# Cross attention: projections, pooled sum and output's small products on 32-column tiles of TensorE

### Which function is being tuned?

```python
xq = _layernorm(result, ln2_g, ln2_b)
xs = _layernorm(src, ln2_g, ln2_b)          # src: (32, 1500, 128)
kv = xs @ ed_wkv                            # (128, 256): keys and values
k2, v2 = (_heads(t) for t in jnp.split(kv, 2, axis=-1))
q2 = _heads(xq @ ed_wq)
wei2 = jnp.einsum('bhtd,bhjd->bhtj', q2, k2) * scale
wei2 = jax.nn.softmax(wei2, axis=-1)
ed_out = _merge(jnp.einsum('bhtj,bhjd->bhtd', wei2, v2)) @ ed_wproj + ed_bproj
...
pooled = rms_norm(mem_out.mean(axis=1), mem_pool_norm_w)   # second block; mem_out is the context
```

### Which lines change?

The helper `by_columns` writes a product as up to four matmuls of 32 columns of the stationary operand each, on four column tiles of the array. The key pieces, the value products, the pooled sum and output's two turns go through it. Output's first turn is a product with the identity, two wide pieces of 112 columns instead of four of 56; its rows stand two heads' halves apart (112 rows), VectorE masks them with `own_rows`, and the turn back is a product with `fold`, which adds the two halves. The transpose of `neg_max` in step 9 moves ahead of the fillers.

```diff
@@ constants
+    fold = (p[:, None] % T == np.arange(T)[None]).astype(np.float32)
+    fold[2 * T:] = 0
+    own_rows = (p[:, None] // T == np.arange(2)[None]).astype(np.float32)
@@ buffers
-            o_rec = sb2("o_rec", [T, 16])
-            o_rows = sb2("o_rows", [T, C])
+            o_rec = sb2("o_rec", [2 * T, 8])
+            o_rows = sb2("o_rows", [2 * T, C])
@@ -832,6 +837,14 @@
                 def _(pe):
                     pe.wait_ge(cleared, 3)
 
+                    def by_columns(out, lhsT, rhs):
+
+                        for c in range(0, out.shape[0], 32):
+                            e = min(c + 32, out.shape[0])
+                            last = nc.tensor.matmul(out[c:e], lhsT[:, c:e], rhs, start=True, stop=True,
+                                                    tile_position=(0, c), skip_group_check=True)
+                        return last
+
                     def pv(d, k, r, wait):
 
                         wait("probs_ready", d, k + 1)
@@ -864,8 +877,8 @@
                                 if u == 2:
                                     wait("k_read", d, 1)
                             lo, hi = KEYS_CUT[u][part], KEYS_CUT[u][part + 1]
-                            last = nc.tensor.matmul(ring_of(b + d - 2, u)[:, lo:hi], w_kv[:, 0:128],
-                                                    xs_t[:, 500 * u + lo:500 * u + hi], start=True, stop=True)
+                            last = by_columns(ring_of(b + d - 2, u)[:, lo:hi], w_kv[:, 0:128],
+                                              xs_t[:, 500 * u + lo:500 * u + hi])
                             if part == 1:
                                 last.then_inc(Q["k_done"], 1)
 
@@ -929,6 +942,13 @@
                                 wait("shift_in", 0, 32)
                                 wait("probs_ready", 0, 0)
                                 scores(b, r, s)
+                            if has(1) and s == NEG:
+                                wait("neg_ready", 1, 1)
+                                if has(-1):
+                                    wait("on_ready", -1, 1)
+                                else:
+                                    wait("pooled", 3, 1)
+                                nc.tensor.transpose(misc[0:8, 0:2 * T], neg_max[:], ident[0:2 * T, 0:2 * T]).then_inc(Q["neg_t_done"], 1)
                             for u, part in pieces(KEYS, b, s) if has(2) else ():
                                 key_piece(b, u, part, 2)
                             for u, k in VALUES.get(s, ()) if has(2) else ():
@@ -936,9 +956,9 @@
                                     wait("k_read", 2, u + 2)
                                 elif k == 0:
                                     wait("values_ready", 2, 1)
-                                last = nc.tensor.matmul(ring_of(b, 3 + u)[:, 128 * k:128 * k + 128],
-                                                        xs_t[:, 4 * KEY * u + KEY * k:4 * KEY * u + KEY * k + KEY],
-                                                        w_kv[:, 128:256], start=True, stop=True)
+                                last = by_columns(ring_of(b, 3 + u)[:, 128 * k:128 * k + 128],
+                                                  xs_t[:, 4 * KEY * u + KEY * k:4 * KEY * u + KEY * k + KEY],
+                                                  w_kv[:, 128:256])
                                 if k == 3:
                                     last.then_inc(Q["v_done"], 1)
                             for u in turns(b, s) if has(3) else ():
@@ -964,28 +984,20 @@
                                 if has(3):
                                     wait("pooled", 3, 1)
                                 alone(pe)
-                                for e in range(4):
-                                    last = nc.tensor.transpose(misc[0:T, 128 * e:128 * e + 128],
-                                                               o_wide[:, T * e:T * e + T], ident)
+                                for e in range(2):
+                                    last = by_columns(misc[0:2 * T, 128 * e:128 * e + 128],
+                                                      o_wide[:, 2 * T * e:2 * T * e + 2 * T], ident)
                                 last.then_inc(Q["o_t_done"], 1)
                             if has(-1) and s == O_BACK:
                                 wait("o_rows_ready", -1, 1)
                                 alone(pe)
-                                nc.tensor.transpose(misc[:, 0:T], o_rows[:], ident[0:T, 0:T]).then_inc(Q["o_rows_t_done"], 1)
-                            if has(1) and s == NEG:
-                                wait("neg_ready", 1, 1)
-                                if has(-1):
-                                    wait("on_ready", -1, 1)
-                                else:
-                                    wait("pooled", 3, 1)
-                                nc.tensor.transpose(misc[0:8, 0:2 * T], neg_max[:], ident[0:2 * T, 0:2 * T]).then_inc(Q["neg_t_done"], 1)
+                                by_columns(misc[:, 0:T], o_rows[:], fold[0:2 * T, :]).then_inc(Q["o_rows_t_done"], 1)
                             if has(4) and s == SUM:
                                 wait("sums_ready", 4, 1)
                                 wait("pooled", 3, 1)
                                 if has(1):
                                     wait("shift_ready", 1, 1)
-                                nc.tensor.matmul(misc[:, 0:1], sums[:, KT // 2 + b % 2, :], ones[:], start=True, stop=True
-                                                 ).then_inc(Q["pool_done"], 1)
+                                by_columns(misc[:, 0:1], sums[:, KT // 2 + b % 2, :], ones[:]).then_inc(Q["pool_done"], 1)
                     steps(emit)
 
                 @block.scalar
@@ -1145,14 +1157,14 @@
                                 keep_best(UNITS[s], d)
                             if has(-1) and s == O_ROWS:
                                 wait("o_t_done", -1, 1)
-                                t4 = misc[0:T, :].rearrange("p (e h q r) -> p e h q r", e=2, h=2, q=4)
-                                rec = o_rec[:].rearrange("p (e h q) -> p e h q", e=2, h=2)
-                                o_link(nc.vector.reciprocal(o_rec[:], misc[0:T, :].rearrange("p (n r) -> p n r", r=32)[:, :, 16]))
-                                rows = o_rows[:].rearrange("p (e q h d) -> p e q h d", e=2, q=4, h=2)
+                                t3 = misc[0:2 * T, 0:256].rearrange("p (n r) -> p n r", r=32)
+                                o_link(nc.vector.reciprocal(o_rec[:], t3[:, :, 16]))
+                                rows = o_rows[:].rearrange("p (n h d) -> p n h d", h=2, d=D0)
                                 for h in range(2):
-                                    ins = nc.vector.tensor_tensor(rows[:, :, :, h, :], t4[:, :, h, :, 8 * h:8 * h + 8],
-                                                                  rec[:, :, h, :].unsqueeze(3).broadcast_to([T, 2, 4, 8]),
-                                                                  ALU.mult)
+                                    ins = nc.vector.scalar_tensor_tensor(rows[:, :, h, :], t3[:, :, D0 * h:D0 * h + D0],
+                                                                         own_rows[0:2 * T, h:h + 1],
+                                                                         o_rec[:].unsqueeze(2).broadcast_to([2 * T, 8, D0]),
+                                                                         ALU.mult, ALU.mult)
                                 ins.then_inc(Q["o_rows_ready"], 1)
                             if has(-1) and s == O_KEEP:
                                 wait("o_rows_t_done", -1, 1)
```

More of the change, by code:

```diff
@@ L58, in constants @@
     valid = (p < J - (KT - 1) * KEY).astype(np.float32)[:, None]
-    table = np.concatenate([ident, own_head, own_in_pair, own_half, causal0, causal1, cos, sin, valid], 1)
+    fold = (p[:, None] % T == np.arange(T)[None]).astype(np.float32)
+    fold[2 * T:] = 0
+    own_rows = (p[:, None] // T == np.arange(2)[None]).astype(np.float32)
+    table = np.concatenate([ident, own_head, own_in_pair, own_half, causal0, causal1, cos, sin, valid, fold, own_rows], 1)
     return np.ascontiguousarray(table.astype(np.float32))
-CONST_WIDTH = 128 + 8 + 2 + 2 + 64 + NK1 + 64 + 64 + 1
+CONST_WIDTH = 128 + 8 + 2 + 2 + 64 + NK1 + 64 + 64 + 1 + T + 2
 def program(nc, dram):
@@ L94, in program @@
         valid = const[:, at:at + 1]; at += 1
+        fold = const[:, at:at + T]; at += T
+        own_rows = const[:, at:at + 2]; at += 2
         w_projx = sb("w_projx", [128, C])
```

### Where does the old version spend its time?

One profiled execution on the slowest core, in us unless ns is written; L12 is line 12 of the kernel. 1 busy time (PEld: TensorE's weight loads), 2 busy tenths in 40 slices (PEclk: granted clock), 3 DMA queues, 4 the chain that ended last, 5 costly groups with the idle time before them and its releaser, 6 DMA issues. The chain is left out here.

```text
span 1249.1 us, 38154 instructions
## 1 busy us (share of the span) xinstructions
PE 1124.8 (90%) x15980; PEld 757.4 (61%) x15980; DVE 919.8 (74%) x1743; ACT 753.1 (60%) x1077; POOL 838.8 (67%) x1235
## 2 busy tenths in 40 slices
PE   2979879999999999999999999999767699899885
PEld 1556645666666666666666666666443457575664
DVE  6778867888787887778877778776458768686733
ACT  1334476777777777777777777777513336364451
POOL 2686477787888878878788787881027887766500
PEclk9999888999999999999999999999978899998998
DMA  7200043232222323323223132121000000000000
GB/s 175 84 2 2 17 135 103 78 110 81 99 91 87 107 75 105 99 69 117 83 87 117 64 107 97 64 73 44 2 18 0 2 3 2 7 2 2 9 6 11
DMA packets 70790, 75.99 MB, mean 61 GB/s; under 512 B 21596, under 2 KB 65372, under 8 KB 70492
## 3 DMA queue, kind: packets, MB, share of 16 engines
q1 hardware_dynamic: 70620, 73.57, 18.9%
HBM read 32.89 MB, written 0.92 MB: 27 GB/s over the span
## 5 line engine op out<-in xcount | busy, mean ns | idle before, releaser
L1129 DVE TENSOR_REDUCE tops_sb<-ps_b 112x2 f32<-112x1000 f32 x378 | 453.2, 1199 | 149.5 <-PE ps_b L899 147.1
L1054 ACT ACTIVATE probs_sb<-ps_a 128x896 f32<-128x896 f32 x352 | 322.6, 917 | 118.8 <-PE ps_a L851 118.8
L842 PE MATMUL ps_d<-probs_sb,values_sb 128*32 128x112 f32 x6144 | 228.0, 266 | 0.6 <-ACT probs_sb L1054 0.5
L899 PE MATMUL ps_b<-keys_sb,queries_sb 64*112 64x500 f16 x756 | 161.2, 417 | 14.6 <-DVE tops_sb L1129 9.5
L226 POOL TENSOR_SCALAR context_sb<-context_sb,ln_sb 125x128 f32<-125x128 f32 x384 | 167.5, 455 | 7.7 <-POOL ln_sb L244 7.6
L842 PEld LDWEIGHTS ps_d<-probs_sb,values_sb 128*32 128x32 f32 x6144 | 134.8, 109 | 40.2 <-issue 7.2
L851 PEld LDWEIGHTS ps_a<-queries_sb,keys_sb 64*128 64x128 f16 x3072 | 125.3, 102 | 50.4 <-ACT probs_sb L1054 9.0
L851 PE MATMUL ps_a<-queries_sb,keys_sb 64*128 64x112 f16 x3072 | 141.3, 210 | 6.2 <-ACT probs_sb L1054 6.0
L867 PE MATMUL ps_c<-xs_t_sb,w_kv_sb 128*128 128x200 f32 (+1 forms) x384 | 123.8, 420 | 0.9 <-ACT xs_t_sb L1079 0.9
L939 PE MATMUL ps_c<-w_kv_sb,xs_t_sb 128*128 128x128 f32 x768 | 118.9, 291 | 2.1 <-ACT values_sb L1073 2.1
L761 POOL TENSOR_TENSOR k_split_sb<-k_rows_sb,k_split_sb 128x500 f16<-128x500 f32 x96 | 109.1, 1136 | 8.0
(11 more groups left out here) (267 smaller groups left out, 1912.9 us busy)
## 6 DMA issues: line engine op xcount, KB each, us to landing
keys_sb<-k_split_sb SPq DMA_DIRECT2D x288, 125.0 KB, 2.4
context_sb<-in_ctx SPq DMA_DIRECT2D x32, 750.0 KB
queries_sb<-q_split_sb SPq DMA_DIRECT2D x21, 112.0 KB, 6.0
keys_sb<-in_ones SPq DMA_DIRECT2D x3, 375.0 KB, 4.0
w_qk_sb<-in_w_qkv SPq DMA_DIRECT2D x1, 1024.0 KB, 11.5
queries_sb<-shift_sb SPq DMA_DIRECT2D x64, 1.8 KB
x_all_sb<-in_x SPq DMA_DIRECT2D x2, 448.0 KB
out<-y_sb SPq DMA_DIRECT2D x8, 112.0 KB
```

Of the source, the lines that this page charges most:

```text
L842: last = nc.tensor.matmul(o_bank[32 * (g % 4):32 * (g % 4) + 32, 112 * (g // 4):112 * (g // 4) + 112], values[r][:, k, g, :], probs[k % 2] ...
L899: last = nc.tensor.matmul(scan_of(b + d, n)[0:2 * T, 512 * e:512 * e + 500], queries_of(b + d, e, g), keys[(r + d) % 3][64 * e:64 * e + 64 ...
L1054: nc.scalar.activation(probs[s % 2][:].rearrange("p (e n) -> p e n", e=2), halves(ps_a[:, :]), ACT.Exp).then_inc(Q["probs_ready"], 1)
L1129: nc.vector.tensor_reduce(tops[(b + d) % 2][:, :, n // 3, n % 3], scan_of(b + d, n)[0:2 * T, :].rearrange("p (e n) -> p e n", e=2)[:, :, 0 ...
```

### What were the times without the change?

| what | us |
|---|---|
| median of 3 runs | 1248.02 (1246.98 to 1249.63) |
| the profiled execution, its span | 1249.1 |
| PE busy (TensorE matmul) | 1124.8 (90%), 15980 instructions |
| PEld busy (weight loads) | 757.4 (61%) |
| DVE busy (VectorE) | 919.8 (74%) |
| POOL busy (GpSimd) | 838.8 (67%) |
| ACT busy (ScalarE) | 753.1 (60%) |

### What happened to the run time?

New time over old: 0.9751, so faster.

The changed kernel takes 1218.29 us (median of four runs, 1211.9 to 1221.75) against 1248.1 us: the ratio is 0.9751, 95% interval 0.973 to 0.9772.

A forecast was written before the change was run, and what follows sets the result against it. The prediction took the cycle of scan, VectorE reduction and next scan, about 1.76 us per step, and TensorE in heavier steps as bounds; 0.8 us over 30 sequences, 24 us, gave 1224 us, 1209 to 1243 in 8 of 10 cases.

The forecast's parts named there:

- The main cause: Cross attention, ahead of projections: the change removes a switch between tile shapes, 0.17 us between weight loads.
- The rate of the tiles: Three value products on 32-column tiles: 24 instructions instead of 6, in 0.60 us at the existing tiles' rate.
- The rival: Four times the matmuls and loads don't overlap; each projection costs 0.1 us more, 1274 us in all; slower 0.11.
- A step with value products: Cross attention: about 0.8 us in place of 0.87, plus 0.17 saved ahead, up to 0.2 us won.
- The floor: Cross attention: the next scan waits for VectorE's maxima from the one buffer, so no step is under about 1.76 us.
- the cap per sequence: Twelve scans take 22.4 us against 12 x 1.76 = 21.1, so about 1.3 us per sequence can be won.
- The count of 0.8 us per sequence: Cross attention's expected gain per sequence, below 1.3 us as two steps keep other limits; over 30 sequences 24 us.
- Step 10: The cross attention step with the shifts: claimed to keep another limit than TensorE's projections; no size given.
- keys give nearly as much as values: Key projection pieces on 32-column tiles: nearly the gain of the value products, which was up to 0.2 us per step.
- TensorE alone: Cross attention without the limit of the scan's cycle: TensorE would win about 1.7 us per sequence.
- The small products: Transposed output on the same tiles wins some 0.1 to 0.2 us; pooled sum after a full-width turn may lose 0.1.
- The sum: Whole kernel: 0.8 us per sequence over 30 sequences gives 24 us, hence 1224 us predicted.

### Why was the prediction right, and which terms were off?

A sequence takes twelve steps, numbered 0 to 11. In each, TensorE computes a scan (scores, which VectorE reduces to their maxima), the product with the values, and a filler behind it: a piece of the key projection, three products of the value projection, or turns (transposes).

The main cause is the one forecast. In the kernel before, TensorE goes from the product with the values, on tiles of 32 columns, to a full-width projection, and its weight loads pause 0.17 us at that change of shape; on tiles of the same shape the pause is gone, and the projection runs faster besides. The kernel took 1248.1 us before, 1218.3 with the whole change, and 1221.7 with the projections alone on 32-column tiles. With the projections on 64-column tiles, which the product with the values doesn't have, the pause was back and the kernel took 1242.2 us.

The Trainium skill, "TensorEngine Tiling (Array Packing)", section "Key Properties", says that a change of the tiling mode drains TensorE. The trace agrees: behind the product with the values, the pause stood ahead of full-width and 64-column projections alike, 0.17 us in each step looked at, and not ahead of 32-column ones.

Point by point:

- **The rate of the tiles** was forecast from the weight loads of the product with the values: 24 instructions in 0.60 us. They took 0.66 us, overlapping the loads before them. The rival, that four times the instructions would not overlap and cost 0.1 us per projection, fell: a projection of three value products took 0.77 us to the next scan, not more than 0.87. (Its price, 26 us, counted eight steps with a projection; the kernel has nine, so it would have been 29.)
- **A step with value products** was to win up to 0.2 us. It fell from 1.93 to 1.72 us, 0.21: 0.11 from starting earlier behind the product with the values, 0.10 from the projection itself. The last of the four fell to 1.81 only.
- **The floor was misread.** "No step is under about 1.76 us" was read from a key step (a step with a piece of the key projection) of before, in which a scan followed the end of the reduction by 0.10 us. It looked like a cycle of scan, reduction, scan. But TensorE needed the same 1.76 us there: with the reduction of the kernel before cut from 1.20 to 0.99 us (a fifth of the scores left out of the maximum), those steps stayed at 1.77 us. The real cycle is 1.72 us, as the trace after shows it, where the next scan's weight loads wait 0.63 us for VectorE. So the cap per sequence was 22.51 - 12 x 1.72 = 1.87 us, not 1.3. One step of the kernel before, the first with turns, was at 1.74 us already.
- **The count of 0.8 us per sequence** was a third too low: it came out as 1.2 us. The four value steps gave 0.74, and steps 3 and 4, with key pieces and above the floor before, 0.23. The rest lies where the forecast had put little or nothing: 0.11 in the steps held to be at their floor (two with key pieces, one with turns), 0.06 in step 0, 0.11 in step 10, less 0.05 in step 11. Step 10, in which VectorE makes the shifts from the transpose of neg_max (the maxima), was held to keep its limit, and fell from 1.83 to 1.72 us. That was not the projections: with them alone on the tiles it stayed at 1.83, and with the rest of the change alone it fell too. The rest of the change holds that transpose moved ahead of the turn. The move was not run by itself, but before (first line) VectorE waited 0.18 us for the transpose, and after (second line) no wait is shown:

```profile
601.52 0.26 DVE L1137 CAST shift_sb<-ps_d 8x112 f16<-8x112 f32 x1 [0.18 <-PE ps_d L981]
...
598.24 0.25 DVE L1149 CAST shift_sb<-ps_d 8x112 f16<-8x112 f32 x1
```
- **The cap itself was there after the change.** In the changed kernel the same shorter reduction takes the time from 1218.3 to 1199.1 us and the key steps from 1.72 to 1.57. TensorE needs only 1.57 us in them, so the scan's cycle takes back 0.15 us in each. The forecast that keys give nearly as much as values was right for TensorE alone: with the short reduction in both kernels, key steps fell from 1.77 to 1.57 us, and a sequence from 22.32 to 20.67, 1.65 us, where 1.7 were forecast for TensorE alone.
- **The small products** were to win 0.1 to 0.2 us (output) and lose 0.1 (pooled sum). They brought next to nothing. With the projections alone on the tiles a sequence took 21.46 us, with the whole change 21.30; of these 0.16 us, 0.14 lie in steps 9 and 10, where neg_max is transposed and used. Against the projections alone, step 0, with output's turn, fell from 2.20 to 2.09 us and step 4 from 1.77 to 1.71, but step 3, with the turn back, rose from 1.75 to 1.84, and the pooled sum's step from 1.76 to 1.81, with a pause of 0.16 us behind the full-width turns. On their own, with the projections at full width, they made the kernel slower, 1253.3 us: the gap ahead of output's turn grew from 0.11 to 0.24 us, and the scan came 0.23 us behind the start of the turn back instead of 0.01.
- **The sum**: the profiled execution is 39 us shorter, 35.8 of them from the first reduction to the last; the other 3 us lie outside and weren't followed. The median is 30 us shorter. That the forecast of 24 us came so near this is luck in part: its 0.8 us stood for 1.2, and the median shows 9 us less than the traces. The profiled execution after is the shortest of the four (1211.9 us) and had the highest mean granted clock, 0.964; the others had 0.959, 0.960 and 0.956 at 1217.8, 1218.8 and 1221.8 us. What else they lose isn't shown, as they have no trace. A lead is the wait of a sequence's first scan for its keys' transfer, which the trace before has once, with 2.1 us, and the trace after seven times. In the trace after, waits of the scan's weight loads (L912; L1141 is the reduction):

```profile
PEld ps_b L912 <- DVE tops_sb L1141: 102.0, 258, 1.5
...
PEld ps_b L912 <- issue: 14.0, 56, 0.8
...
PEld ps_b L912 <- DMA keys_sb<-k_split_sb: 5.7, 7, 2.2
```

(us in total, times, longest.) With the projections alone on the tiles, in a profiled execution of 1221.9 us, that wait came to 6.8 us, and four of its 28 steady sequences took 21.8 to 22.6 us instead of 21.46.

### What carries over to other kernels?

Where an engine alternates between products of different tile shapes, count the changes of shape, and look at the weight loads for a pause at each one: here a full-width product, split into four tiles of its neighbour's shape, runs four times the instructions and is faster. Look at the neighbours on both sides before splitting a small product: the pooled sum, put on small tiles behind full-width turns, gained a pause of 0.16 us, and the small products together brought next to nothing. And a wait that ends just as an engine becomes free doesn't yet make a floor: two limits of the same length look alike in a trace, and only shortening one of them tells which sets the step.

### What was not expected of the hardware?

- The splitting pays even where the pause stays. Three value products, 6 matmuls at full width, took 0.87 us to the next scan, 12 on 64-column tiles 0.81, 24 on 32-column tiles 0.77.
- The pause is not one figure: 0.17 us of idle weight loads between the product with the values (112 columns) and a projection, 0.24 between full-width key pieces of 200 columns and the turn back, 0.29 between key pieces on 64-column tiles and the turn back on 32, 0.32 between key pieces on 32-column tiles and the output's turns as they were before. What makes the difference was not tried.
